# A routed-expert kernel: batch 2's router chain on VectorE, expert weights loaded two pairs ahead, eight shared steps in front

**Profile.** The page is one execution under the profiler, slowest core; times in us unless marked ns, Lnnn a source line. Parts: engine busy times, 40 slices in busy tenths (PEclk is TensorE's granted clock), DMA queues, the critical chain, the costliest instruction groups (busy, mean ns, idle before and its releaser), DMA issues.

```text
span 238.7 us, 4203 instructions
## 1 busy us (share of the span) xinstructions
PE 178.0 (75%) x1308; PEld 143.2 (60%) x1308; DVE 149.2 (62%) x372; ACT 108.3 (45%) x215; POOL 119.6 (50%) x143
## 2 busy tenths in 40 slices
PE   0744998996999699859866708789598969999400
PEld 0613887895998599859645506567475747666300
DVE  4469979879689978961588461865244443444244
ACT  0413864755674556462536302355364555655000
POOL 2299750401972277227825720377746554756400
PEclk9999999999999799979997965999999999999955
DMA  6300101189030011001100112245333332311195
GB/s 172 141 3 3 18 5 7 9 323 413 35 114 25 17 37 57 4 0 45 45 0 25 45 47 61 69 117 139 105 95 94 84 109 74 104 37 49 47 329 191
DMA packets 20392, 19.68 MB, mean 82 GB/s; under 512 B 8211, under 2 KB 17299, under 8 KB 20100
## 3 DMA queue, kind: packets, MB, share of 16 engines
q1 hardware_dynamic: 17681, 14.62, 20.5%
q0 software_dynamic: 2304, 4.79, 5.5%
q10 hardware_dynamic: 387, 0.01, 0.1%
HBM read 13.42 MB, written 6.91 MB: 85 GB/s over the span
## 4 chain that ended last, share of the span: by engine, by line
PE 25%; DVE 21%; DMA 14%; SPq 13%; issue 12%; POOL 9%; ACT 5%; POOLq 1%
PE ps_m L1016 7%; PE ps_t L997 5%; DVE lg L630 4%; DVE mx L626 4%; DMA zs<-vw,x_all 4%; DMA w_up<-w2m 4%; SPq L273 4%; POOL xs L386 3%; PE ps_lg L1117 3%; DMA vw<-zs 3%; POOL xs L388 3%; SPq L274 3%; SPq L266 2%; PE ps_lg L984 2%; SPq L286 2%
## 5 line engine op out<-in xcount | busy, mean ns | idle before, releaser
L395 POOL DMA_INDIRECT zs<-vw,x_all x40 | 38.6, 964 | 23.0 <-DVE vw L824 15.7
L1117 PE MATMUL ps_lg<-w_up_sb,xbt 128*128 (+1 forms) x112 | 40.4, 485 | 0.3 <-ACT xbt L520 0.3
L1016 PEld LDWEIGHTS ps_m<-vw,pt 128*128 128x128 f32 x320 | 38.2, 194 | 1.6 <-issue 1.0
L1016 PE MATMUL ps_m<-vw,pt 128*128 128x99 f32 (+1 forms) x320 | 38.9, 277 | 0.0
L802 DVE TENSOR_TENSOR lg<-ps_lg,lg 128x352 f32<-128x352 f32 x28 | 14.7, 524 | 31.8 <-ACT lg L526 30.1
L487 ACT ACTIVATE lg<-lg 128x1232 f32<-128x1232 f32 x16 | 19.7, 1231 | 30.1 <-DVE lg L630 30.1
L997 PE MATMUL ps_t<-cst,lg 128*128 128x128 f32 x160 | 26.3, 302 | 7.8 <-ACT lg L487 4.6
L495 ACT ACTIVATE pt<-ps_t 128x512 f32<-128x512 f32 (+1 forms) x48 | 23.3, 518 | 12.6 <-PE ps_t L997 12.2
L997 PEld LDWEIGHTS ps_t<-cst,lg 128*128 128x128 f32 x160 | 20.0, 157 | 11.7 <-ACT lg L487 6.5
L386 POOL DMA_INDIRECT xs<-xpa,idx_a x16 | 15.9, 996 | 20.3 <-DVE xpa L750 16.1
L810 DVE SCALAR_TENSOR_TENSOR h_sb<-lg 128x352 f32<-128x352 f32 x28 | 14.7, 525 | 16.0 <-ACT lg L538 15.4
(11 more groups left out here) (170 smaller groups left out, 354.9 us busy)
## 6 DMA issues: line engine op xcount, KB each, us to landing
x_all<-xs SPq DMA_DIRECT2D x40, 66.0 KB, 1.9
vw<-zs SPq DMA_DIRECT2D x4, 512.0 KB, 5.9
w_up_sb<-w_up SPq DMA_DIRECT2D x1, 1584.0 KB, 6.8
up_last_sb<-up_last SPq DMA_DIRECT2D x1, 1584.0 KB, 10.1
out<-acc SPq DMA_DIRECT2D x4, 256.0 KB, 2.7
x_all<-x SPq DMA_DIRECT2D x1, 768.0 KB, 6.5
w_up<-w2m SPq DMA_DIRECT2D x20, 32.0 KB, 2.1
zs<-vw,x_all POOLq DMA_INDIRECT x40, 2.3
```

What stands on the lines that cost most here:

```text
L395: pool.indirect_dma_start(zs, bass.IndirectOffsetOnAxis(ap=xblk[k][:, i * ROW + P:i * ROW + P + 1].bitcast(u32), axis=0), yo[k][:, i * D:( ...
L1016: last = pe.matmul(ps_m[:, o + w0:o + w1], tile_of(pt[i % 2], c), vw[:, v0 + w0:v0 + w1], start=(c == 0), stop=(c == NZC - 1))
L1117: last = pe.matmul(dst, tile_of(xbt[j % 2], i), w_up_sb[:, cols], start=True, stop=True)
```

**Old kernel.**

| what | before |
|---|---|
| time, median of 3 runs | 239.53 us |
| the profiled execution's own time | 240.84 us |
| its span in the profile | 238.7 us |
| PE, DVE, ACT, POOL busy | 178.0, 149.2, 108.3, 119.6 us |
| mean granted TensorE clock | 0.934 |
| scatters of results (L395) | 40, mean 964 ns on POOL |
| loads of the results (`vw<-zs`) | 4 of 512 KB, median 5.9 us from issue to landing |

**Task.**

```python
def _expert(x, w1, b1, w3, b3, w2, b2):
    h = jax.nn.silu((x @ w1 + b1) * (x @ w3 + b3))
    return h @ w2 + b2
...
    scores = jax.nn.softmax(xf @ gate_w.T, axis=-1)
    biased = scores + gate_b
    _, idx = lax.top_k(biased, K)
    w = jnp.take_along_axis(scores, idx, axis=-1) * ROUTER_SCALE
    rw = jnp.zeros((T, E), dtype=xf.dtype).at[jnp.arange(T)[:, None], idx].add(w)
...
    y = jnp.einsum('te,ted->td', rw, oe)
    z = _expert(xf, sw1, sb1, sw3, sb3, sw2, sb2)
    return (y + z).reshape(shape)
x = x + _L0_xattn_ref(_layernorm(x, axis=-1), ctx_1024, ...)
x = x + _L0_ffn_ref(_layernorm(x, axis=-1), ...)
```

**Modification.** Ahead of the pairs there are 8 shared steps where there were 6, and none behind them. The tie breaking and the split of the scores of batch 2 move from GpSimd to VectorE (`ties_here`, `split_here`, which batch 3 had already); GpSimd sends one tile of batch 2, then takes `rstd2_step(3)`, then sends the rest. `load_pair` is cut into `load_weights` and `load_blocks`; the weights of a pair are issued two pairs ahead (`AHEAD`), and the wait for the buffer stands in `load_weights`. The router work of batches 2 and 3 is put at other steps. A token's two rows in `zs` are numbered so that a partition reads its results as one run per batch.

```diff
@@ -43,7 +43,8 @@
 SP_PIECES = 18
 NEARLY = 16
 NES = NEARLY // 2
-FRONT = 6
+FRONT = 8
+AHEAD = 2
 SEQ = [("shared", s) for s in range(FRONT)] + [("pair", s) for s in range(NSB)] + [("shared", s) for s in range(FRONT, NSH)]
 NSTEP = len(SEQ)
 
@@ -259,24 +260,31 @@
             sp.dma_start(w2c_sb[0:HC + 1, :], w2c).then_inc(w2_in, 16)
             sp.dma_start(xs[DEAD:DEAD + E * P, :], fill[E * P:2 * E * P, :]).then_inc(dead_in, 16)
 
-            def load_pair(s):
+            def load_weights(s):
                 k = s % RING
                 if s >= RING:
                     sp.wait_ge(z_done[k], 32 * (s // RING))
+                _, (second,) = nc.values_load_multi_w_load_instructions(
+                    tab[0:1, 2 * s + 1:2 * s + 2], [SP_ENGINE], min_val=0, max_val=E,
+                    skip_runtime_bounds_check_because="a count of at most 8 comparisons that hold")
+                sp.dma_start(w2_up[k][HS:P, :], w2m[HS:P, bass.ds(second * D, D)]).then_inc(blk_in[k], 16)
+
+            def load_blocks(s):
+                k = s % RING
                 _, rows = nc.values_load_multi_w_load_instructions(
                     tab[0:1, NBLK + 2 * s:NBLK + 2 * s + 2], [SP_ENGINE], min_val=0, max_val=XROWS - P,
                     skip_runtime_bounds_check_because="a block's row follows from counts that sum to 4096")
-                _, (second,) = nc.values_load_multi_w_load_instructions(
-                    tab[0:1, 2 * s + 1:2 * s + 2], [SP_ENGINE], min_val=0, max_val=E,
-                    skip_runtime_bounds_check_because="a count of at most 8 comparisons that hold")
                 for i in range(2):
                     sp.dma_start(xblk[k][:, i * ROW:(i + 1) * ROW], xs[bass.ds(rows[i], P), :]).then_inc(blk_in[k], 16)
-                sp.dma_start(w2_up[k][HS:P, :], w2m[HS:P, bass.ds(second * D, D)]).then_inc(blk_in[k], 16)
 
             sp.wait_ge(tab_ready, 1)
+            for s in range(AHEAD):
+                load_weights(s)
             sp.wait_ge(sent, 16 * 2 * NT * (B - 1))
             for s in range(RING):
-                load_pair(s)
+                load_blocks(s)
+                if s + AHEAD < RING:
+                    load_weights(s + AHEAD)
 
             sp.wait_ge(frow_ready, 1)
             _, rows = nc.values_load_multi_w_load_instructions(
@@ -285,18 +293,24 @@
             for e in range(E):
                 sp.dma_start(xs[bass.ds(rows[e], P), :], fill[e * P:(e + 1) * P, :]).then_inc(fill_in, 16)
             for s in range(RING, NES):
-                load_pair(s)
+                load_weights(s)
+                load_blocks(s)
             sp.wait_ge(tab_ready, 2)
             sp.wait_ge(dead_in, 16)
             sp.wait_ge(fill_in, 16 * E)
+            for s in range(NES, NES + AHEAD):
+                load_weights(s)
             sp.wait_ge(sent_last, 16 * 2 * NT)
             for s in range(NES, NSB):
-                load_pair(s)
+                load_blocks(s)
+                if s + AHEAD < NSB:
+                    load_weights(s + AHEAD)
 
             for k in range(RING):
                 sp.wait_ge(z_done[k], 32 * len(range(k, NSB, RING)))
+            results = zs[0:2 * B * S, :].rearrange("(p i s) d -> p i s d", p=P, s=2)
             for b in range(B):
-                sp.dma_start(zl[b], zs[2 * b * S:2 * (b + 1) * S, :].rearrange("(t p s) d -> p t s d", p=P, s=2)).then_inc(zl_in[b], 16)
+                sp.dma_start(zl[b], results[:, b * NT:(b + 1) * NT]).then_inc(zl_in[b], 16)
             for b in range(B):
                 sp.wait_ge(fin_ready, b + 1)
                 sp.dma_start(out[b, :, :], acc[:, b * S:(b + 1) * S]).then_inc(out_done, 16)
@@ -375,7 +389,7 @@
                 pool.tensor_tensor(gm[:, :], gm[:, :], gmb[:, :], ALU.subtract).then_inc(split_ready, 1)
 
             def send(b, tiles):
-                if tiles[0] == 0:
+                if 0 in tiles:
                     pool.wait_ge(pads, 11)
                     pool.wait_ge(idx_ready, 2 * (b + 1))
                     pool.wait_ge(xpb_ready, b + 1)
@@ -449,11 +463,9 @@
             split_scores(1)
             second_copy(2)
             send(1, range(NT))
-            break_ties(2)
-            chosen_scores(2)
+            send(2, range(1))
             rstd2_step(3)
-            split_scores(2)
-            send(2, range(NT))
+            send(2, range(1, NT))
             second_copy(3)
             send(3, range(NT))
             for s in range(NSB):
@@ -569,19 +581,19 @@
             for j in range(NSTEP + 1):
                 if j + 1 < NSTEP:
                     move_block(j + 1)
-                if j == 3:
-                    move_x2(B - 1)
-                if j == 4:
+                if j == 6:
                     router_exp(B - 1)
                 if j < NSTEP:
                     move_u(j)
+                if j == 4:
+                    move_x2(B - 1)
                 if j == 0:
                     move_aot(B - 1)
                 if j >= 1:
                     move_ht(j - 1)
                 if j < NSTEP:
                     tanh_step(j)
-                if j == 2:
+                if j == 3:
                     normalise2(B - 1)
 
         @block.vector
@@ -726,21 +738,21 @@
                 dve.tensor_tensor(idx_a[:, tiles], pos_sum[:, :], pos_b[:, :], ALU.subtract).then_inc(idx_ready, 1)
                 dve.tensor_tensor(tok(eqb[:, :]), tok(posm[:, :]), per_token(pos_b), ALU.is_equal).then_inc(eqb_ready, 1)
 
-            def last_ties():
+            def ties_here(b):
                 lower = cst[:, C_LT:C_LT + E * E].unsqueeze(1).broadcast_to([P, NT, E * E])
                 eq3 = ceq[:, :].rearrange("p (t n) -> p t n", t=NT)
-                dve.wait_ge(gcmp, 2 * B)
+                dve.wait_ge(gcmp, 2 * b + 2)
                 dve.tensor_tensor(eq3, eq3, lower, ALU.mult).then_inc(ties_ready, 1)
-                dve.wait_ge(ties_ready, B)
+                dve.wait_ge(ties_ready, b + 1)
                 dve.tensor_tensor(cgt[:, :], cgt[:, :], ceq[:, :], ALU.add).then_inc(gcmp_ready, 1)
 
-            def last_split():
-                dve.wait_ge(chosen_ready, B)
-                dve.tensor_tensor(gm[:, :], gs[:, :], chosen[:, (B - 1) * NT * E:B * NT * E], ALU.mult).then_inc(gm_chain, 1)
-                dve.wait_ge(eqb_ready, B)
-                dve.wait_ge(gm_chain, 2 * B - 1)
+            def split_here(b):
+                dve.wait_ge(chosen_ready, b + 1)
+                dve.tensor_tensor(gm[:, :], gs[:, :], chosen[:, b * NT * E:(b + 1) * NT * E], ALU.mult).then_inc(gm_chain, 1)
+                dve.wait_ge(eqb_ready, b + 1)
+                dve.wait_ge(gm_chain, 2 * b + 1)
                 dve.tensor_tensor(gmb[:, :], gm[:, :], eqb[:, :], ALU.mult).then_inc(gm_chain, 1)
-                dve.wait_ge(gm_chain, 2 * B)
+                dve.wait_ge(gm_chain, 2 * b + 2)
                 dve.tensor_tensor(gm[:, :], gm[:, :], gmb[:, :], ALU.subtract).then_inc(split_ready, 1)
 
             def weights(b):
@@ -887,45 +899,49 @@
             for j in range(NSTEP + 2):
                 if j == 0:
                     router_softmax(B - 2)
-                if j == 2:
+                    ties_here(B - 2)
+                if j == 1:
                     slots(B - 2)
                     places(B - 2)
                 if j == 3:
                     block_rows(0)
                     note_taken()
-                if j == 4:
-                    router_scores(B - 1)
-                if j == 6:
+                if j == 8:
                     block_counts(1)
-                if j == 7:
-                    block_rows(1)
                 if j < NSTEP:
                     p_step(j)
-                if j == 2:
-                    shift2(B - 1)
+                if j == 0:
+                    choose(B - 2)
+                    carry_step(B - 2)
+                if j == 1:
+                    split_here(B - 2)
+                    weights(B - 2)
+                if j == 6:
+                    router_softmax(B - 1)
+                    ties_here(B - 1)
                 if j < NSTEP:
                     gate(j)
                 if j >= 2:
                     move_y(j - 2)
-                if j == 0:
-                    choose(B - 2)
-                    carry_step(B - 2)
                 if j == 1:
                     residual(B - 1)
                     ln2(B - 1)
                 if j == 2:
-                    weights(B - 2)
                     block_counts(0)
-                if j == 4:
-                    router_softmax(B - 1)
-                    last_ties()
+                if j == 3:
+                    shift2(B - 1)
+                if j == 5:
+                    router_scores(B - 1)
+                if j == 6:
                     choose(B - 1)
                     carry_step(B - 1)
-                if j == 5:
+                if j == 7:
                     slots(B - 1)
                     places(B - 1)
-                    last_split()
```

(21 more changed lines are left out.)

**Outcome.** Change in run time: +6.7%.

| | before | after |
|---|---|---|
| time, median of 4 runs | 239.66 us | 255.46 us (254.77 to 255.52) |
| ratio | | 1.0665, 95% interval 1.063 to 1.070 |
| span of the profiled execution | 238.7 us | 253.6 us |
| pair 0 turned (first transposes on TensorE) | 143.99 us | 142.91 us |
| pair 8 turned | 173.99 us | 175.88 us |

A forecast was written before the change was run, and what follows sets the result against it. The prediction took the pairs to be bound by their late start behind batch 2's sends and by the ring of seven buffers. About 8 us lost against 6.5 us gained gave plus 1.5 us, so 241.0 us, range 235.5 to 246.5 us.

The forecast's parts named there:

- the ring: Pairs 8 to 19: seven buffers, not TensorE's products at 2.77 us a step, set the pace; four pairs took 12.3 us.
- 8 us lost: Pairs 8 to 19: blocks wait for the scatter of s-6, not s-7; 42 to 44 us where 35 were.
- 6.5 us gained: Pair 8 about 4 us sooner, about 2 us behind pair 19, perhaps 0.5 us from the contiguous read of results.
- the price of the short ring: Pairs 8 to 19: a lap of 12.3 to 12.9 us carries three pairs, not four; about 8 us more.
- the earlier start of pair 8: Ahead of pair 8: batch 2's sends and two more shared steps in TensorE's idle stretch bring it about 4 us sooner.
- The falling clock: Pairs 8 to 19: TensorE idle between laps may cost clock and lengthen a lap; no size, given for the upper end.
- batch 2's sends earlier, so the pairs earlier: Ahead of the pairs: batch 2's sends start about 5 us and end about 4 us earlier; pair 8 about 4 us sooner.
- The end: Behind pair 19: no shared steps delay its last products, about 2 us; contiguous read of results, perhaps 0.5 us.
- The read of the results as one run per partition: At the kernel's end: the contiguous read of results gains perhaps 0.5 us.
- The strongest way to the other side: Batch 3's sends and the first scatters move forward 5 us or more, giving a larger lead; time ends at 236 us.

**Why the prediction was wrong: the ring was right, its size and most of the gain were not.**

The forecast was 241.0 us, 1.5 us of loss as the difference of 8 us lost and 6.5 us gained. Measured were 15.8 us of loss. The main cause is the one that was named: the wait for a buffer moved into a weights' load that is issued two pairs ahead, and the queue runs in order, so that the blocks of pair s wait for the scatter of pair s-6 and not s-7. With weights one pair ahead and everything else of the change kept, the kernel takes 240.9 us, ratio 0.9988 to the kernel before; with three ahead 273.6. One buffer fewer each time.

A pair is turned when TensorE begins the transposes of its blocks; a lap is the time from one pair's turn to the turn that it sets free through its scatter, four pairs on with seven buffers, three with six. Two steps of the forecast failed: the price of the short ring (6 us too low) and the earlier start of pair 8 (4 us of gain, where 1.9 us were lost).

- **The short ring was put at 8 us; it cost 14.0 us** between pair 8 and pair 19 (49.3 instead of 35.3 us). The lap was taken as unchanged, 12.3 to 12.9 us for three pairs; three of them are 36.9 to 38.7 us, which leaves about 5 us for the last two pairs of the 42 to 44 forecast. In the kernel after the laps took 13.4, 15.0 and 13.8 us, 42.2 together, and the last two pairs 7.1. So the laps were forecast 3.5 to 5.3 us too short, the last two pairs about 2 us.
- **What the forecast put at nothing in its sum is the clock.** TensorE, idle for 2.3 to 4.95 us ahead of the first pair of each lap, came back at the lower clock behind three of these four waits (0.86 granted in the stretch against 1.00), so part of the work ran at 1.2 GHz (four `up` products in 2.4 us instead of 1.3) inside the chain that frees the next buffer. Where the clock held, or nearly, the forecast lap was right, and only the last two pairs were not: with the new loads alone in the kernel before (clock 0.96) laps took 12.7, 12.4 and 12.6 us, the last two pairs 7.0 and the stretch 44.8, and with one unused product per pair added to the kernel after (clock 1.00) 12.0, 12.6 and 12.7 us, 8.6 and 45.9; that kernel took 252.7 us, 2.8 us less. TensorE waited about as long in the kernel after as in the kernel before with the same loads (12.6 and 11.8 us), but its work took 36.75 us instead of 32.91. The falling clock was mentioned in the forecast, but only as a reason for the upper end of the range; it belonged in the sum. The Trainium skill (TensorE: Matmul & The Clock Gate, section HAM oscillation) describes this: gaps in which TensorE waits for transfers pull it to half rate, and the work behind them pays. The trace agrees: after a wait of 4.95 us two transposes took 0.66 us instead of 0.41.
- **Pair 8 was to come 4 us sooner; it came 1.9 us later.** The step that failed is "batch 2's sends earlier, so the pairs earlier". Batch 2's sends (GpSimd's scatters of tokens to `xs`) did begin 4.2 us sooner (123.69 instead of 127.90 us), and TensorE's 8.1 us of idling ahead of pair 0 went. But pair 7 waits for the first scatter of results, which stands behind batch 3's eight sends on GpSimd, and these began at 152.63 us where they had begun at 152.62: batch 3's router had been put two steps further back, as many steps as had been added in front. So TensorE waited 2.85 us behind pair 0 for batch 3's ranking, and pair 1 was turned at 149.24 us instead of 149.38. Pair 7 was turned at 170.71 us instead of 171.19, 18.1 us behind the first send. With six shared steps in front (and weights one ahead) the sends began at 157.40 us and pair 7 was turned at 175.38, 18.0 us behind.
- **Two more limits stood at the same place.** In the kernel before two releases of pair 7 met: SyncE's queue had issued its last fill at 166.2 us, and the first scatter, begun on GpSimd at 164.00, landed at about the same time (an estimate, by that kernel's median of 2.3 us from issue to landing). The change moved the first 6.8 us forward and not the second: SyncE's queue was done at 159.4 us and waited 6.8 us for the scatter. Sends 5 us sooner alone don't help either: with batch 3's router put back to its old steps they began at 148.62 us, but TensorE, held up by that router work, turned pair 0 at 149.80 us (143.89 without that move), the first scatter waited for pair 0's products until 163.35, and pair 7 was turned at 171.08. So at least three limits meet near 171 us, and moving one of them alone gains nothing.
- **Between pairs 7 and 8 the kernel after lost 2.4 us more** (5.2 instead of 2.8 us). Pair 8 waited for pair 2's scatter, which landed at 171.75 us. With weights one pair ahead, where it waits for pair 1's, the interval is still 4.25 us, with 3.55 us for the load of the blocks; so 0.9 us is the ring, and the rest isn't settled by the runs.
- **The end was to give 2.5 us; it gave 1.0.** Without shared steps behind pair 19 its products still stand behind those of pairs 16 to 18 in TensorE's order, and the last pairs come together, so that GpSimd's scatters queue at 1.26 us each: six in a row from 232.13 to 239.40 us. From pair 19's turn to the last landing are 15.5 us, where there were 16.0. The read of the results as one run per partition gave 0.5 us, as forecast (from the last landing to the last sum on VectorE 10.5 us instead of 11.0).
- **The strongest way to the other side** was that batch 3's sends would move forward by 5 us. They did not move, and where batch 3's router was put back so that they began 5 us sooner (148.62 us against 153.61, both with weights one pair ahead), the kernel took 241.55 us instead of 240.9.

What stays open is why the same six buffers leave nine shorter waits in the kernel before with the new loads alone (the longest 2.27 us, 249.7 us in all) and five waits of up to 4.95 us, one long one per lap, in the kernel after.

**What to carry to other kernels.**

In a queue that runs in order, a prefetch that waits for its own buffer makes everything behind it wait too: count buffers by the wait that stands last ahead of a load, not by the load's own. Before a stage is credited with an earlier start, look for every queue that its next release goes through: here the queue of loads, GpSimd's sends and TensorE's own steps ended at nearly the same time, so that relieving one gave nothing. And where a ring already sets the pace, a buffer fewer can cost more than its share: where the waits gathered into one long one per lap, the clock fell for the work that frees the next buffer, and the stretch grew by 14.0 us; where they stayed short, the same loads cost 9.5.

**What the runs showed of the hardware that was not expected.**

The holes that lowered the clock were short: after a wait of 2.30 us ahead of pair 8 the transposes already took 0.66 us, while in the same trace waits of 2.16 us ahead of pair 7 and of 2.85 us ahead of pair 17 left them at 0.41. So the length of the wait just ahead did not decide it. In the kernel with weights three pairs ahead every second pair came back at the lower clock, after waits of 5.6 to 6.3 us. A single unused product of 0.87 us per pair was enough to hold the clock at 1.00 over the whole stretch, and more than paid for itself: 252.7 us against 255.5.
